# All four heads scored twice with one exponential, and the attention-weighted sum in two column blocks

**Trace summary.** One profiled execution on the slowest core, in us unless ns is written; L12 is line 12 of the kernel. 1 busy time (PEld: TensorE's weight loads), 2 busy tenths in 40 slices (PEclk: granted clock), 3 DMA queues, 4 the chain that ended last, 5 costly groups with the idle time before them and its releaser, 6 DMA issues.

```text
span 870.8 us, 14852 instructions
## 1 busy us (share of the span) xinstructions
PE 767.4 (88%) x4668; PEld 200.2 (23%) x4668; DVE 763.7 (88%) x1433; ACT 781.4 (90%) x1557; POOL 594.3 (68%) x591
## 2 busy tenths in 40 slices
PE   4298998999989999999999899899998999999993
PEld 3122222222222222222222222222222222222220
DVE  2288998899988999989998899889998899999993
ACT  1399999999999999999989999999998999899992
POOL 3066776586975867668776778758687586775763
PEclk9689999999999999999999999999999999999997
DMA  9892785637954579737877297554795377780300
GB/s 243 204 260 58 197 152 181 173 74 227 208 129 137 110 224 235 172 79 152 178 209 189 55 244 161 156 158 92 214 252 126 112 121 194 217 205 2 68 17 23
DMA packets 195717, 135.17 MB, mean 155 GB/s; under 512 B 177488, under 2 KB 177488, under 8 KB 195632
## 3 DMA queue, kind: packets, MB, share of 16 engines
q1 hardware_dynamic: 192800, 131.65, 60.5%
q10 hardware_dynamic: 2832, 2.49, 1.6%
HBM read 87.79 MB, written 9.36 MB: 112 GB/s over the span
## 4 chain that ended last, share of the span: by engine, by line
ACT 52%; DVE 19%; PE 17%; issue 8%; DMA 2%; ACTq 1%; POOL 0%; POOLq 0%; DVEq 0%
ACT probs L753 28%; DVE z L836 11%; ACT lows L746 10%; ACT probs L747 8%; PE numer L576 8%; PE z L538 6%; DVE probs L836 4%; ACT proj L685 2%; ACT o_sb L710 2%; PE misc L513 1%; ACT squares L702 1%; DMA w_val<-in_L_gnn_kernel 1%; DVE misc L875 1%; DVE yb L879 1%; PE misc L473 1%
## 5 line engine op out<-in xcount | busy, mean ns | idle before, releaser
L836 DVE SCALAR_TENSOR_TENSOR z<-z,maskT 128x512 f32<-128x512 f32 (+1 forms) x864 | 537.7, 673 | 0.0
L400 POOL TENSOR_TENSOR probs<-probs,lows 128x512 f32<-128x512 f32 (+1 forms) x288 | 359.8, 1249 | 239.8 <-ACT probs L747 231.1
L538 PE MATMUL z<-self_st,other_st 64*128 64x512 f16 (+1 forms) x2016 | 430.8, 379 | 67.9 <-ACT probs L753 46.7
L753 ACT ACTIVATE probs<-z 128x512 f32<-128x512 f32 (+1 forms) x864 | 463.6, 592 | 23.4 <-PE z L538 20.5
L576 PE MATMUL numer<-probs,vals 128*32 128x512 f32 (+1 forms) x2304 | 301.8, 596 | 4.2 <-ACT o_sb L710 4.2
L836 DVE SCALAR_TENSOR_TENSOR probs<-z,maskT 128x512 f32<-128x512 f32 (+1 forms) x288 | 191.5, 665 | 73.1 <-PE z L538 72.5
L538 PEld LDWEIGHTS z<-self_st,other_st 64*128 64x128 f16 x2016 | 110.4, 94 | 478.6 <-ACT probs L753 239.4
L746 ACT ACTIVATE lows<-z 128x512 f32<-128x512 f32 (+1 forms) x288 | 174.4, 606 | 31.6 <-DVE probs L836 30.5
L747 ACT ACTIVATE probs<-probs 128x512 f32<-128x512 f32 (+1 forms) x288 | 184.3, 640 | 0.0
L368 POOL TENSOR_SCALAR mask<-edges 128x1500 int16<-128x1500 f32 x96 | 138.6, 1444 | 16.0 <-DMA edges<-in_adj 8.3
L576 PEld LDWEIGHTS numer<-probs,vals 128*32 128x32 f32 x2304 | 46.0, 108 | 84.0 <-issue 56.6
(11 more groups left out here) (66 smaller groups left out, 235.8 us busy)
## 6 DMA issues: line engine op xcount, KB each, us to landing
edges<-in_adj SPq DMA_DIRECT2D x88, 750.0 KB, 6.0
parts_dram<-part SPq DMA_DIRECT2D x14, 384.0 KB, 4.1
self_st<-parts_dram SPq DMA_DIRECT2D x56, 96.0 KB, 3.4
other_st<-parts_dram SPq DMA_DIRECT2D x56, 96.0 KB, 4.1
edges<-in_adj SPq DMA_DIRECT2D x8, 468.8 KB
x_sb<-in_x SPq DMA_DIRECT2D x8, 352.0 KB
out<-cent SPq DMA_DIRECT2D x8, 352.0 KB
maskT<-mask SPq DMA_TRANSPOSE x96, 3.7
```

Of the source, the lines that this page charges most:

```text
L400: pool.tensor_tensor(p, p, lows[:, g % 2, 0:WIDTH[st]], ALU.mult).then_inc(pooled, 1)
L538: return nc.tensor.matmul(z[:, v % BUFS, 0:WIDTH[st]], other_st[par][rows, h // RG, c * P:(c + 1) * P], self_st[par][rows, h // RG, st * W ...
L753: nc.scalar.activation(slot, bank, ACT.Exp, scale=LOW).then_inc(expd, 1)
L836: return nc.vector.scalar_tensor_tensor(out, z[:, v % BUFS, 0:WIDTH[st]], FLOOR, maskT[(par + st) % 2][:, c, 0:WIDTH[st]], ALU.max, ALU.mult)
```

**Timings so far.**

| | before |
|---|---|
| time, median of 3 (lowest, highest) | 873.48 us (873.09, 873.86) |
| profiled execution: time, span | 872.52 us, 870.8 us |
| ACT, PE, DVE, POOL busy | 781.4, 767.4, 763.7, 594.3 us |
| exponentials: L753 x864, L746 x288, L747 x288 | 463.6, 174.4, 184.3 us |
| mask by VectorE, L836: to the bank x864, to SBUF x288 | 537.7 us (673 ns each), 191.5 us |
| score matmuls, L538 x2016 | 430.8 us (379 ns each) |
| value matmuls, L576 x2304 | 301.8 us (596 ns each) |
| GpSimd's product, L400 x288 | 359.8 us |
| chain that ended last: ACT, DVE, PE | 52%, 19%, 17% |

**Computes.**

```python
feats   = einsum('bnf,hfo->bhno', h, kernel)
f_self  = einsum('bnf,hfd->hbnd', h, attention_kernel)
f_other = einsum('bnf,hfd->hbdn', h, attention_kernel_2)
masked  = a[None] * einsum('hbnd,hbdm->hbnm', f_self, f_other)
masked  = where(masked >= 0, masked, 0.2 * masked) / sqrt(16)
masked  = masked + where(a == 0, -1e9, 0.0)
attn    = softmax(masked, -1) * where(a == 0, 0.0, 1.0)
out     = relu(einsum('bhnm,bhmo->bhno', attn, feats) + bias)
x       = layernorm(x + out)
```

**Change tried.** Head 0 is treated as the others: its masked product stays in the bank, the score is added a second time, and one exponential follows. The second exponential, GpSimd's product, the tile `lows` and the semaphores between them go. The values of a group are summed in two blocks of columns (0 to 255 and 256 to the end), the first after the second lift of a later group, the second after its fourth.

```diff
-LEAK = 0
-LIFTS = UNITS - 1
+LIFTS = UNITS
...
 VALUES_LAG = 2
+HW = W // 2
 LIFT_LAG = 3
...
-ORDER = (("s", 0), ("l", 0), ("s", 1), ("l", 1), ("s", 2), ("l", 2), ("s", 3), ("v", 0))
+ORDER = (("s", 0), ("l", 0), ("s", 1), ("l", 1), ("v", 0), ("s", 2), ("l", 2), ("s", 3), ("l", 3), ("v", 1))
...
-            def multiply(g, b, par):
-
-                st = g // NT
-                p = probs[:, g % PROBS, LEAK, 0:WIDTH[st]]
-                pool.wait_ge(grown, at(b, GB, g + 1))
-                pool.tensor_tensor(p, p, lows[:, g % 2, 0:WIDTH[st]], ALU.mult).then_inc(pooled, 1)
...
-                        multiply(st * NT + c, b, par)
...
                 pe.wait_ge(masked, at(b, LB, k + 1))
-                v = k // LIFTS * UNITS + k % LIFTS + 1
-                (wide_scores if large else scores)(v, par, False).then_inc(lifted, 1)
-
-            def big_lift(g, b, par):
-
-                pe.wait_ge(big_masked, at(b, GB, g + 1))
-                wide_scores(g * UNITS + LEAK, par, False).then_inc(big_lifted[par], 1)
-
-            def values(g, b, par):
+                (wide_scores if large else scores)(k, par, False).then_inc(lifted, 1)
+
+            def values(g, b, par, half):
                 st, c = g // NT, g % NT
+                cols = slice(half * HW, HW if half == 0 else WIDTH[st])
                 pe.wait_ge(expd, at(b, VB, UNITS * (g + 1) + BUFS))
-                pe.wait_ge(pooled, at(b, GB, g + 1))
                 if c == 0:
                     pe.wait_ge(numer_free, at(b, NS, st + 1))
                 for h in range(H):
-                    m = nc.tensor.matmul(numer[h * OW:(h + 1) * OW, 0:WIDTH[st]], vals[par][:, c, h, :],
-                                         probs[:, g % PROBS, h, 0:WIDTH[st]], start=c == 0, stop=c == NT - 1,
+                    m = nc.tensor.matmul(numer[h * OW:(h + 1) * OW, cols], vals[par][:, c, h, :],
+                                         probs[:, g % PROBS, h, cols], start=c == 0 and half == 0, stop=c == NT - 1,
                                          skip_group_check=True)
-                m.then_inc(pv_done, 1)
+                if half == 1:
+                    m.then_inc(pv_done, 1)
...
                         elif op == "l":
                             k = n * LIFTS + i - LIFT_LAG
                             if k >= 0:
                                 lift(k, b, par, large)
                         elif g >= 0:
-                            values(g, b, par)
+                            values(g, b, par, i)
                         elif not first:
-                            values(GB + g, b - 1, 1 - par)
+                            values(GB + g, b - 1, 1 - par, i)
...
             for g in range(GB - VALUES_LAG, GB):
-                values(g, B - 1, 1)
+                for half in range(2):
+                    values(g, B - 1, 1, half)
...
-                    if v % UNITS == LEAK:
-                        act.wait_ge(raised, at(b, GB, g + 1))
-                        if b or g >= 2:
-
-                            act.wait_ge(pooled, at(b, GB, g - 1))
-                        nc.scalar.activation(lows[:, g % 2, 0:WIDTH[st]], bank, ACT.Exp, scale=LOW).then_inc(expd, 1)
-                        nc.scalar.activation(slot, slot, ACT.Exp, scale=LOW).then_inc(grown, 1)
-                    else:
-                        if v % UNITS == 1:
-
-                            act.wait_ge(pv_done, at(b, GB, g + 1))
-                        act.wait_ge(lifted, at(b, LB, g * LIFTS + v % UNITS))
-                        nc.scalar.activation(slot, bank, ACT.Exp, scale=LOW).then_inc(expd, 1)
+                    if v % UNITS == 0:
+
+                        act.wait_ge(pv_done, at(b, GB, g + 1))
+                    act.wait_ge(lifted, at(b, LB, v + 1))
+                    nc.scalar.activation(slot, bank, ACT.Exp, scale=LOW).then_inc(expd, 1)
...
-            def masked_part(out, v, par):
-
+            def relu_mask(v, b, par):
                 st, c = v // SV, v // UNITS % NT
-                return nc.vector.scalar_tensor_tensor(out, z[:, v % BUFS, 0:WIDTH[st]], FLOOR,
-                                                      maskT[(par + st) % 2][:, c, 0:WIDTH[st]], ALU.max, ALU.mult)
-
-            def relu_mask(v, b, par, large):
-                st, g = v // SV, v // UNITS
-                bank, slot = z[:, v % BUFS, 0:WIDTH[st]], probs[:, g % PROBS, LEAK, 0:WIDTH[st]]
+                bank = z[:, v % BUFS, 0:WIDTH[st]]
                 if v % SV == 0:
                     dve.wait_ge(mask_in, at(b, NS * TURNS, (st + 1) * TURNS))
                 dve.wait_ge(scored, at(b, VB, v + 1))
-                if v % UNITS != LEAK:
-                    masked_part(bank, v, par).then_inc(masked, 1)
-                    return
-
-                dve.wait_ge(pv_done, at(b, GB, g + 1))
-                if not large:
-                    masked_part(slot, v, par).then_inc(raised, 1)
-                else:
-
-                    masked_part(bank, v, par).then_inc(big_masked, 1)
-                    dve.wait_ge(big_lifted[par], at(b // 2, GB, g + 1))
-                    dve.memset(slot, 0.0).then_inc(raised, 1)
+                nc.vector.scalar_tensor_tensor(bank, bank, FLOOR, maskT[(par + st) % 2][:, c, 0:WIDTH[st]],
+                                               ALU.max, ALU.mult).then_inc(masked, 1)
```

More of the change, by code:

```diff
@@ L133, in gat_layer @@
         probs = sb("probs", [P, PROBS, H, W], F32)
-        lows = sb("lows", [P, 2, W], F32)
         o_sb = sb("o_sb", [P, W], F32)
@@ L176, in gat_layer @@
         lifted = sem("lifted")
-        raised = sem("raised")
         expd = sem("expd")
-        grown = sem("grown")
-        pooled = sem("pooled")
         pv_done = sem("pv_done")
@@ L200, in gat_layer @@
         big_scored = sem("big_scored")
-        big_lifted = [sem(f"big_lifted{p}") for p in range(2)]
-        big_masked = sem("big_masked")
         big_read = sem("big_read")
@@ L603, in groups @@
                     pe.sem_inc(big_turned, 1)
-                    pe.sem_inc(big_lifted[par], GB)
                 for n in range(GB):
@@ L618, in groups @@
                             score(v, b, par, large)
-                            if i == LEAK and large:
-                                big_lift(n, b, par)
                         elif op == "l":
@@ L929, in units @@
                     dve.sem_inc(big_parts, PARTS)
-                    dve.sem_inc(big_masked, GB)
                 for v in range(VB):
-                    relu_mask(v, b, par, large)
+                    relu_mask(v, b, par)
                     if v - PREP_LAG in PREP_AT[VALS_ROUNDS:] and not last:
```

**After the run.** The edit cost 2.7% of the run time.

The changed kernel takes 896.62 us (894.96 to 899.06) against 873.29 us (872.41 to 873.86): 1.027 times as long, interval 1.0245 to 1.0296. It is slower by 23 us, where 822 us had been forecast.

The account below looks back on a forecast made before the run. VectorE was to set the end: 30 us of start, 753 us of VectorE's work at today's spacing, 16 us of end and some 3% of waits on TensorE make about 822 us, predicted between 792 and 865.

Parts of the forecast that it names:

- ScalarE is ahead in the steady stretches, so taking its second exponential away helps: Steady stretches: ScalarE busy 103 to 105 of 110 us; four exponentials need about 2.1 us a group, so it stops limiting.
- VectorE sets the end after the change: Changed kernel: VectorE, its work unchanged, needs at least 705 us for 288 groups, 753 at today's spacing, and sets the end.
- the term for VectorE's waits: Whole kernel: some 3% of waits on TensorE, bringing the upper figure of 799 us to about 822 us.
- The low end of the sum: VectorE: masks following each other every 0.60 us plus 35 us of other work, at least 705 us; 751 us with start and end.
- Score matmuls run in pairs, so TensorE has room: TensorE, each group: four score pairs at some 0.21 us plus values make about 2.1 us, under VectorE's need.
- About 0.2 us a group for the split: TensorE's values in twice as many, half as wide pieces: perhaps 0.2 us added to 1.07 us a group.
- The way to the other side: Scores don't pair, 0.21 us each, split values 0.1 to 0.2 us more: TensorE limits at about 905 us; slower given 0.19.

**Why the prediction was wrong.**

**The main cause of the measured 23 us.** The change removed the work that paced GpSimd, and it shortened the distance between the last values of a stage and the first of the next from seven score matmuls to four. Both made TensorE idle around the starts of stages, and its clock then fell to 1.2 GHz: for 91 us of the span in all, against 31 before. A single wait that slows GpSimd again brings 896.62 us to 867.42; ScalarE's copy of the sums one exponential earlier brings it to 873.27; both bring it to 843.84, with the same matmuls. The groups at stage starts (the first three of each stage) took 39.5 us more than before the change, the last ones 3.5, and the eight between 17.9 less.

- **"ScalarE is ahead in the steady stretches, so taking its second exponential away helps" was wrong.** It rested on busy shares of 94 to 95% of ScalarE. But its instructions overlap at their ends: three exponentials took 1.57 us and one 0.60, so they follow each other every 0.49 us, and five need some 2.4 us a group (an estimate), about as much as VectorE's four masks at 0.60. The two were level, and relieving ScalarE alone brought nothing: the kernel before, with ScalarE relieved by 89 us of busy time and nothing else lightened, took 877.99 us against 872.72.
- **"VectorE sets the end after the change" was right for the middle of the stages.** With one of its four masks cut to 64 columns, and the two stalls mended, the kernel went from 843.84 to 779.99 us. But groups in which VectorE has nothing but its four masks take 2.24 us (476 columns) and 2.39 (512) in both kernels, and VectorE is busy in all of the 6.73 us of three such groups in a row, before and after, so it seems to have set their pace before as well; no run cut its work in the kernel before. There was little for the change to free.
- **The step that failed: the term for VectorE's waits.** The forecast added 30 us of start, 753 us of VectorE's work, some 3% (23 us) of waits on TensorE and 16 us of end to 822 us. The windows of the kernel before and of the changed one between start and end (length, then busy time of PE, PEld, DVE, ACT, POOL):

```profile
30.00:855.00 825.00, 754.56 (x4622) 191.74 (x4622) 752.75 (x1399) 772.99 (x1540) 581.84 (x559) 0.99 0.62 155
30.00:875.00 845.00, 784.93 (x7169) 237.73 (x7170) 755.50 (x1395) 662.15 (x1247) 224.39 (x271) 0.95 0.61 151
```

  VectorE's work was sized rightly, 755.5 us, but it waited 89.5 us and not 23. It had already waited 72 before the change, and the sum supposed, with no row for it, that a lighter ScalarE would remove most of that. It doesn't: in the kernel before, with ScalarE's work alone cut, VectorE still waited 75.1 us for scores over the whole span, against 72.5. Even with both stalls mended some 54 us of waits are left. The low end of the sum, 705 us of VectorE's work, was short as well: four masks a group, at 2.39 us for 192 groups and 2.24 for 96, make 674 us, which leaves 79 of the 753 us for its other work, and not 35.
- **"Score matmuls run in pairs, so TensorE has room" was right.** With a mask cut the same matmuls fitted into 779.99 us. The 2304 score matmuls are busy for 429.3 us, the 2016 before for 430.8. A half-block of values and its four scores follow each other in 1.11 us, as these starts from the timeline of the changed kernel show, which makes 2.22 us a group where 2.1 had been forecast:

```profile
526.49 0.64 PE L556 MATMUL numer<-probs,vals 128*32 128x256 f32 x8
...
527.60 0.64 PE L556 MATMUL numer<-probs,vals 128*32 128x256 f32 x8
...
528.71 0.64 PE L556 MATMUL numer<-probs,vals 128*32 128x256 f32 x8
```

  The Trainium skill (Trainium Kernel Development and Optimization, Performance Expectations) says that matmul busy time is a bad measure of how close a kernel is to its limit, because matmuls are pipelined; by the unchanged busy time of 288 more matmuls the trace agrees.
- **"About 0.2 us a group for the split" was right in size, and the split cost nothing on balance in the middle.** It is 71 us of busy time in 288 groups, 0.25 us each. The prediction left out that the split is also what gains: with the values in one block again the eight middle groups of the stages take 539.8 us, against 519.6 with two blocks and 537.5 before the change.
- **The way to the other side, TensorE as the limit at 905 us, came near the time by another cause.** That the times lie close is chance: TensorE's matmuls are the same at 896.62 us, at 843.84 with both stalls mended, and at 779.99 with a mask cut as well.
- **GpSimd was taken as free time only.** Its product had held it to one group at a time. Without it, it made four masks in 6.00 us without a pause, and VectorE's three root operations (12 columns, the first steps of the layer norm's inverse root), 0.16 us each when undisturbed, took 1.12, 1.01 and 1.01 in six of the eight graphs; before the change one of the three was held, for 0.92 us. That cost about 1 us in the last group of a graph's first stage (2.80 to 3.76) and 0.9 in the group after (3.32 to 4.24).
- **The hand-over between stages was not looked at.** ScalarE copies a stage's sums out of their bank before the next stage's values may start there. Before, seven score matmuls lay between; now four do, and TensorE waited 23.2 us for the copy, about 1 us a stage, against 4.2 before.

**What to carry to other kernels.**

Before taking work off the busiest engine, find a stretch that nothing disturbs and see which engine runs in it without a gap: two engines can be level, and relief of one then moves nothing. Work that is taken off a side engine may have been its brake: ask what it does next, and what that meets. And where a long step is cut in two and moved earlier, look at the seams between stages, where the distance to what it waits for shrinks too.

**What the hardware showed that was not expected.**

A small VectorE operation waits out a whole GpSimd operation. The three root operations, on 12 columns in SBUF, ended within 0.03 us of the end of a GpSimd mask that had begun 0.34 to 0.46 us before them; each took 1.0 to 1.1 us in place of 0.16. The Trainium skill (SBUF — State Buffer, SBUF: two separate sides) says that the two engines share a pair of SBUF ports as an exclusive lock, held for a whole instruction, with the loser fully blocked; on VectorE's side it names operations in a two-port mode or with two inputs in SBUF. By those ends the trace agrees on the blocking; which mode the three ran in no run here shows. VectorE's big masks, which read PSUM and one SBUF tile, were not held up: none of 1152 took over 0.70 us.

Short stalls cost twice. At 499 us of the changed kernel the clock fell to 1.2 GHz after TensorE had idled for 0.73 us up to 496.96 and for 0.24 us up to 498.48, between lone score matmuls; a third gap, of 0.92 us, lay across the fall. What falls cost can be read from stages that are alike. Of the second stages of six graphs of the changed kernel, one had no fall and took 35.11 us, two had the low clock for 3.4 us and took 36.4 and 36.5, and three had it for 10.2 us and took 38.6 or 38.7; before the change such a stage took 33.7 to 34.0. With both edits one graph's first stage still saw a fall of 3.4 us at its start and took 36.32 us, where those of the next five graphs took 35.00: 1.3 us. The changed kernel had nine falls of 3.4 us and three of 10.2 between start and end, so an estimate from these lengths is 9 x 1.3 + 3 x 3.5, some 22 us. In these stages a fall of 3.4 us cost about as much as the stalls without one (35.11 us against 33.7), and one of 10.2 us more than twice as much.
